# Compares with one source, weights read from PSUM and an earlier weight copy in two attention passes; prefix sums of a sort in two halves

### What does this kernel compute?

```python
# layer 0 (4 heads); self loops are added to the edges
e = leaky_relu(x_l[src] + x_r[dst], 0.2)
logits = einsum('ehc,hc->eh', e, att)
p = exp(logits - segment_max(logits, dst)[dst])
out = segment_sum(x_l[src] * (p / segment_sum(p, dst)[dst])[:, :, None], dst)
# layer 2 (8 heads)
att = sum(relu(x @ Wq + bq)[row] * relu(x @ Wk + bk)[col], -1)
out = segment_sum((x @ W)[col] * segment_softmax(att, row)[:, :, None], row)
```

### Which lines change?

Attention passes: the slot compares become one instruction a tile, with the slot as a scalar for each lane; the value multiply reads the weights from PSUM, and the next transpose into that PSUM waits for the multiply; ScalarE's copy of the weights, still read by the summing product, stands ahead of the activation of z. Sort: the running sums start anew at tile 4 of 8 (`UD` = 4), the lookups of tiles 5 to 7 add the first half's sum in one more product, and the carry is added in two steps.

```diff
                 for g in blocks(s):
-                    mm = pe.matmul(ps_pre[k][:, g:UG], lo[:, b, g], replicate(hi[:, b, g], 1, UG - g),
-                                   start=g == 0, stop=True, skip_group_check=True)
+                    end = UD if g < UD else UG
+                    mm = pe.matmul(ps_pre[k][:, g:end], lo[:, b, g], replicate(hi[:, b, g], 1, end - g),
+                                   start=g in (0, UD), stop=True, skip_group_check=True)
...
+                    if g > UD:
+                        pe.matmul(out, lo_t[:, b, g], prefix[:, b, UD - 1], start=False, stop=False)
                     if g:
                         pe.matmul(out, lo_t[:, b, g], prefix[:, b, g - 1], start=False, stop=False)
...
-                    dve.tensor_tensor(carry[:, k, o], carry[:, k, b], prefix[:, 2 * k + b, UG - 1], ALU.add)\
-                       .then_inc(sum_done[k], 1)
+                    dve.tensor_tensor(carry[:, k, o], carry[:, k, b], prefix[:, 2 * k + b, UD - 1], ALU.add)\
+                       .then_inc(half_done[k], 1)
...
                 if now:
+                    dve.wait_ge(half_done[k], s + 1)
+                    dve.tensor_tensor(carry[:, k, o], carry[:, k, o], prefix[:, 2 * k + b, UG - 1], ALU.add)\
+                       .then_inc(sum_done[k], 1)
                     dve.wait_ge(sum_done[k], s + 1)
...
# attention_pass, tensor engine
-                    wait_count(pe, weight_done, j)
+                    wait_count(pe, val_done, j)
                     pe.transpose(ps_p.rearrange("p g h -> p (g h)"), weight[:, j % 2], c.ident[0:hg, 0:hg])\
...
# scalar engine: this block moves from behind the activation of z to ahead of it
+                if 0 <= k - 3 < GROUPS:
+                    j = k - 3
+                    act.wait_ge(weight_ps, j + 1)
+                    wait_count(act, sums_ps, j - 1)
+                    act.activation(val[:, j % 2, :, D:w], ps_p, ACT.Copy).then_inc(weight_done, 1)
                 if k < GROUPS and not dot:
                     act.wait_ge(z_done, k + 1)
...
# vector engine
-                    dve.tensor_tensor(sel[:, j % 3], replicate(c.iota16[:, 0:P], 1, G),
-                                      replicate(slot[:, j * G:j * G + G], 2, P), ALU.is_equal)
+                    for g in range(G):
+                        t = j * G + g
+                        dve.tensor_single_scalar(sel[:, j % 3, g], c.iota16[:, 0:P], slot[:, t:t + 1], ALU.is_equal)
...
-                                      replicate(val[:, j % 2, :, D:w], 3, width), ALU.mult).then_inc(val_done, 1)
+                                      replicate(ps_p, 3, width), ALU.mult).then_inc(val_done, 1)
```

More of the change, by code:

```diff
@@ L212, in sort_edges @@
         zeroed = kit.sem("sort_zeroed")
+        half_done = [kit.sem(f"sort_half_done{k}") for k in (SRC, DST)]
         stepped, steps_in, steps_out, rises_done, above_done = (
@@ L1176, in _ @@
                        .then_inc(relu_done, 1)
[L1177 to L1181, removed]
                 if 0 <= k - 4 < GROUPS:
```

### What does the profiler show before the change?

The page is one execution under the profiler, slowest core; times in us unless marked ns, Lnnn a source line. Parts: engine busy times, 40 slices in busy tenths (PEclk is TensorE's granted clock), DMA queues, the critical chain, the costliest instruction groups (busy, mean ns, idle before and its releaser), DMA issues. The chain is left out here.

```text
span 9332.9 us, 112131 instructions
## 1 busy us (share of the span) xinstructions
PE 4920.6 (53%) x32954; PEld 3998.4 (43%) x32954; DVE 4469.6 (48%) x15028; ACT 2059.6 (22%) x4735; POOL 5467.9 (59%) x5311
## 2 busy tenths in 40 slices
PE   4567777766666663666664545544433335433232
PEld 2344444445556552665562444443333334322221
DVE  8656666656666664323333556555434443211113
ACT  8223333322222223111111111111222222111010
POOL 0345555546666654666664777765566664566664
PEclk9778888887887875555556777766666667655555
DMA  0011111125555542555553666664344443233332
GB/s 18 19 32 34 34 34 36 34 76 135 144 144 142 143 124 57 117 117 117 116 115 109 191 193 195 196 178 122 95 136 135 137 139 109 74 96 91 90 92 77
DMA packets 1304014, 990.39 MB, mean 106 GB/s; under 512 B 287713, under 2 KB 1192995, under 8 KB 1303411
## 3 DMA queue, kind: packets, MB, share of 16 engines
q0 software_dynamic: 183088, 352.33, 14.8%
q1 hardware_dynamic: 700995, 378.63, 14.5%
q10 hardware_dynamic: 419328, 252.26, 10.0%
HBM read 613.75 MB, written 368.79 MB: 105 GB/s over the span
## 5 line engine op out<-in xcount | busy, mean ns | idle before, releaser
L997 POOL DMA_INDIRECT l_rows<-tab,by_src x1664 | 1767.2, 1062 | 929.9 <-issue 474.7
L715 POOL DMA_INDIRECT sorted_dst<-pay,place_i x783 | 835.8, 1067 | 826.3 <-DVE place_i L663 610.6
L997 POOL DMA_INDIRECT l_rows<-tab,by_dst x832 | 922.7, 1109 | 522.2 <-issue 228.5
L997 POOL DMA_INDIRECT l3a_rows<-tab,by_dst x832 | 805.7, 968 | 447.3 <-issue 227.7
L997 POOL DMA_INDIRECT l3b_rows<-tab,by_dst x832 | 795.7, 956 | 432.0 <-issue 226.3
L1444 PE MATMUL l3b_ps_o<-l3b_rows,l3b_sel 128*128 128x128 f32 x1664 | 370.7, 402 | 827.0 <-DVE l3b_sel L1471 437.1
L1143 PE MATMUL l_ps_z<-l_win,l_sel_t 128*128 128x128 f32 x3328 | 753.3, 352 | 40.7 <-DMA l_win<-win 13.7
L1444 PEld LDWEIGHTS l3b_ps_o<-l3b_rows,l3b_sel 128*128 128x128 f32 x1664 | 329.6, 299 | 868.6 <-DVE l3b_sel L1471 452.6
L1471 DVE TENSOR_SCALAR l3b_sel<-iota,by_dst 128x128 f32<-128x128 f16 x832 | 182.9, 292 | 1012.7 <-remote 902.9
L1143 PEld LDWEIGHTS l_ps_z<-l_win,l_sel_t 128*128 128x128 f32 x3328 | 604.9, 248 | 61.1 <-DVE l_sel_t L1204 24.8
L1468 DVE TENSOR_SCALAR l3a_kind<-iota,etype_at 128x256 f16<-128x256 f16 x832 | 250.6, 301 | 724.3 <-DMA l_win<-win 626.1
(11 more groups left out here) (423 smaller groups left out, 12737.5 us busy)
## 6 DMA issues: line engine op xcount, KB each, us to landing
parts<-l_sums ACTq DMA_DIRECT2D x416, 264.0 KB
l_win<-win SPq DMA_DIRECT2D x1664, 64.0 KB
parts<-l3a_sums SPq DMA_DIRECT2D x208, 512.0 KB
l_row<-slot_rows ACTq DMA_DIRECT2D x624, 128.0 KB
parts<-l_sums ACTq DMA_DIRECT2D x208, 272.0 KB
parts<-l3b_sums SPq DMA_DIRECT2D x208, 256.0 KB
low_bc<-lo_rows SPq DMA_DIRECT2D x194, 256.0 KB
l_rows<-tab,by_src POOLq DMA_INDIRECT x1664
```

Source lines behind the costliest of these rows:

```text
L715: pool.indirect_dma_start(sorted_dst, bass.IndirectOffsetOnAxis(ap=place_i[:, 4 * DST + s % 4, g:g + 1], axis=0), pay[:, col(s, g), :], No ...
L997: pool.indirect_dma_start(rows[:, q, g, :], None, table, bass.IndirectOffsetOnAxis(ap=index[:, k * G + g:k * G + g + 1], axis=0))\
```

### What were the times without the change?

| | us |
|---|---|
| three runs: median (lowest to highest) | 9345.42 (9300.95 to 9389.64) |
| the profiled execution | 9334.65 |
| its span | 9332.9 |
| busy in the span: PE / DVE / ACT / POOL | 4920.6 / 4469.6 / 2059.6 / 5467.9 |

### What was expected?

In the first pass it put GpSimd's floor at 5.0 us a group, VectorE near 4.9, TensorE some 5.8 at half clock. From 9345 us it took 190, 90 (second pass) and 30 (sort): 9035, predicted as 9,040, range 8,880 to 9,210.

### Faster or slower?

Slower: a run takes 3.5% more time than it did.

| | before | after |
|---|---|---|
| median of ten runs, us | 9338.41 | 9678.87 |
| ratio, 95% interval | | 1.0352 (1.0315 to 1.0389) |
| profiled execution's span | 9332.9 | 9638.0 |
| sort ends at | 2002 | 2062 |
| first attention pass, from ScalarE's first copy of sums (`l_sums`) to its last | 1348 | 1442 |

The account below looks back on a forecast made before the run.

Parts of the forecast that it names:

- ScalarE's copy ahead of z takes VectorE's wait away: First attention pass: putting the weights' copy first largely removes the value multiply's 341.6 us idle, 1.75 us a group.
- The two-source compare holds a gather descriptor up, one-source compares don't: First attention pass, GpSimd: the descriptor meeting the compare takes 1.62 us, against 956 ns average in the last pass.
- GpSimd's floor falls to 5.0 us a group: Attention passes: unheld descriptors lower GpSimd's floor; first pass 6.6 to 5.7 us a group, 190 us saved; second 90 us.
- Reading weights from PSUM costs nothing visible: Attention passes, VectorE's value multiply: taking its weights from PSUM adds no visible time.
- The sort gains 30 us: Sort, TensorE: four running-sum products shorten, three 197 ns lookups are added; 0.15 us over 196 turns, 30 us saved.
- The way to the other side, at 9,400 us: Attention passes: compares still hold descriptors, VectorE's longer turn sets pace, TensorE keeps half clock; 9,400 us; slower given 0.04.

Follow-up runs that it names:

- the long pause: The whole change plus a GpSimd memset of 128x1024 f32 after each group's four gathers, against the kernel before: 9080.86 us, ratio 0.9883.

### Why was the prediction wrong?

The prediction was 9,040 us, faster at 0.87; the kernel took 9678.87 us, 3.5% more than before.

**What costs.** The changed instructions free GpSimd, and GpSimd then issues its gathers closer together, one each 1.31 and 1.28 us in the two attention passes instead of 1.45 and 1.47, until it must wait for buffers. During such runs TensorE's results reach the other engines microseconds late, TensorE, VectorE and ScalarE all stand idle, and GpSimd then waits in turn for the value multiply, after which the next run begins. The idle stretches of over 2 us grew from 59 to 297 us in the first attention pass and from 318 to 503 us in the second; the passes lost 94 and 179 us. That GpSimd's pace is the cause is shown by useless work, which cures it: with a memset of about 1 us a group on GpSimd the whole change took 0.988 of the time before (0.984 to 0.992), without it 1.035, and the idle stretches fell to 28 and 5 us. With gathers for only eight of 208 groups they were gone, and the passes took 920 and 798 us. What in the pace matters is not shown as clearly. It isn't the number of gathers between two waits of GpSimd: that fell with the change, and with the long pause GpSimd had no wait at all. The mean distance isn't all of it either: with a memset half as long on the whole change it was 1.45 us in the first pass, as before the change, and 204 us of idle stretches were left.

Point by point:

- *ScalarE's copy ahead of z takes VectorE's wait away.* Right: between 2200 and 3600 us, in the first pass, the idle time before the multiply went from 341.6 us to 0.0. The time came back as waits elsewhere, GpSimd's for the multiply from 204 to 377 us.
- *The two-source compare holds a gather descriptor up, one-source compares don't.* Right: 1111 to 1011 ns in the first pass, and 1157 to 968 in the second, where the multiply's move to PSUM has a share (with it undone, 1043).
- *GpSimd's floor falls to 5.0 us a group, so the groups come faster: 5.7 us in the first pass, 190 us saved, and 90 in the second.* This is the step that failed. The floor did fall, but GpSimd was not what a group waited for, and a faster one was taken to cost nothing; its slower pace had kept the gathers apart. A group took 7.0 and 7.4 us instead. The compares alone, with this gain and little else, cost 1.9% (1.6 to 2.3), and 0.2% when a pause of 0.57 us a group took their gain away again.
- *Reading weights from PSUM costs nothing visible.* Wrong, and for the same reason. The multiply had two SBUF inputs and held gathers up as the compare did (1043 ns a gather in the second pass with it so, 968 with one input in PSUM). With that operand alone put back into SBUF, the loss was 1.4% (1.0 to 1.8) instead of 3.5%. The weights' edits alone cost 1.4% (1.0 to 1.8).
- *The sort gains 30 us.* Wrong in sign. It ended 60 us later in the profiled execution; alone the halves cost 0.29% (0.09 to 0.48), 27 us. The net gain didn't follow from its own terms either: four products that each get about 0.10 us shorter are 0.41 us, and three more lookups of 0.197 us are 0.59. TensorE's busy time in the sort fell all the same, from 5.9 to 5.6 us a turn, but what it saved shows as time in which it waits for its operands. From 600 to 1900 us of the profile after:

```profile
L387 PE MATMUL sort_ps<-prefix,lo_t 128*128 128x49 f16 x1085 | 167.8, 198 | 18.4 <-issue 18.4
...
L369 PE MATMUL sort_ps<-hi,lo 128*128 128x196 f16 x310 | 84.5, 278 | 242.4 <-issue 242.2
...
L385 PE MATMUL sort_ps<-prefix,lo_t 128*128 128x49 f16 x465 | 83.2, 198 | 18.5 <-issue 18.5
```

  The idle time before the running sums went from 108.6 to 242.4 us, and the extra lookups of 198 ns and VectorE's second add joined a chain that goes through every turn. With the sort's halves alone it was 176.7 us, and that sort ended within 10 us of the old one. So this reading is not shown.
- *The way to the other side, at 9,400 us: the four compares still hold descriptors up.* The slower outcome came, but by the opposite road: it is the hold-up's absence that costs. With the compares alone and a pause on GpSimd the same four compares cost 0.2%.

How the loss divides is only roughly additive: 1.9 for the compares, 1.4 for the weights, 0.3 for the sort make 3.6, beside 3.5 measured. The parts and the long pause were measured in sets in which the kernel before took about 9185 us, the whole in one in which it took 9338; the signs for the compares, the weights and the pause are far outside the intervals, the tenths of a point are not.

What stays open is why TensorE's results come late among gathers. The run with almost no gathers took both away, GpSimd's writing of descriptors and the movement of their rows, so it doesn't say which of them TensorE suffers from.

### What carries over to other kernels?

An engine that runs ahead through a ring can be made faster without anything else getting faster: before freeing it, look whether it waits for buffers already (here 204 us of 1400 in the first pass), for then its work only comes closer together and it waits longer. If engines stand idle while nothing that they wait for is busy, compare the instruction that should have released them with the semaphore's record, and see what another engine was doing until the release. A dummy instruction that slows the suspected engine is a cheap test, and here even a gain: 1.2% faster than before. Try more than one length of it: half the length gave back only 2.0 of 3.5 points. When an operand moves between SBUF and PSUM, look which other engine's instructions get faster or slower by it.

### What did the runs show of the hardware?

- Where all compute engines stood idle in the first attention pass after the change, TensorE's semaphores came mostly 3 to 7 us after the modelled end of their matmuls; two that belong to work 0.9 us apart came 0.03 us apart (2809.53 and 2809.56). In 32 of 75 of these cases the release fell within 0.1 us of a recorded landing of a gather, while such moments make up 17% of the pass. With hardly any gathers no semaphore of the scores' transpose came later than 0.02 us after that end.
- VectorE instructions of 128x512 with two SBUF inputs hold up GpSimd's writing of descriptors: a second pass with two such instructions a group had 1157 ns a gather, with only the value multiply 1043, with neither 968. A scan of 32x128 with two SBUF inputs stayed in all three.
- Granted clock: in the attention passes after the change it steps between 1.2 and 2.4 GHz with a mean of 0.80 and 0.69 of full speed; in the run with hardly any gathers it stayed at full speed from 2500 to 3000 and from 4900 to 5400 us, stretches of its two attention passes. After the change 65 of the 75 idle stretches of the first pass had a step down of the clock in them or within 1 us of them, and 73 of the 75 began at full clock. The Trainium skill, TensorE: Matmul & The Clock Gate, Part 1, says that the clock is throttled by default and activity releases it. By that the steps follow the idle time rather than cause it, and the traces agree: the run with hardly any gathers had no idle stretch and the full clock in the two stretches named, and with the long pause the second pass had 96 steps down and 5 us of idle stretches.
